# Routed expert tiles in three fp32r terms, with the experts' weights split early or by GpSimd

### Which function is being tuned?

```python
x = x + cross_attention(layernorm(x), ctx, ctx)      # x 512x512, ctx 8192x512, 16 heads
x = x + gated_scan(layernorm(x))
# the last part, where the change acts: 512 tokens, 16 experts, the best 4 of each token
probs = softmax(x @ gate_w.T)
topv, topi = top_k(probs, 4)
topv = topv / sum(topv)
W = zeros(T, E).at[arange(T)[:, None], topi].set(topv)
h = silu(einsum('th,eih->tei', x, w1))               # w1: 16 x 512 x 512
routed = einsum('tei,ehi,te->th', h, w2, W)          # w2: 16 x 512 x 512
shared = (silu(gate) * up) @ shared_down.T
x = x + routed + shared
```

### What was edited?

The products of the routed tiles go from fp32 to three fp32r terms: 12 matmuls where there were 4. Tokens and hidden rows are split as they leave PSUM, the high part by ScalarE, the low part by VectorE. The weights are split in one of three ways. Six experts (3, 5, 7, 9, 11, 13) are split during the projections, one half-expert per chunk by ScalarE and GpSimd, and kept in DRAM in both parts. Expert 1 is split by VectorE. The other nine are copied DRAM to DRAM during the attention, loaded whole, and split by GpSimd in the ring. The ring holds three experts, not four. GpSimd also weighs and adds the returned rows, all 512 tokens at once, and stores the output.

```diff
-RINGW = 4
+RINGW = 3
+EARLY = tuple(range(3, 15, 2))
...
+                for e in range(len(EARLY)):                       # project_gpsimd
+                    for n, w in enumerate((w1T, w2T)):
+                        half = 2 * e + n
+                        wait(eng, expert_lo, half)
+                        eng.dma_start(wraw[WQ][:, :, :], rows(w[EARLY[e], :, :])).then_inc(s_expert_raw, 16)
+                        wait(eng, s_early, 32 * half)
+                        eng.sem_inc(expert_open, 1)
+                        eng.wait_ge(expert_hi, half + 1)
+                        eng.tensor_tensor(wl[WQ][:, :, :], wraw[WQ][:, :, :], wh[WQ][:, :, :].bitcast(F32), ALU.subtract)\
+                           .then_inc(expert_lo, 1)
+                        eng.wait_ge(expert_lo, half + 1)
+                        for part, src in enumerate((wh[WQ], wl[WQ])):
+                            eng.dma_start(early_d[e, part, n, :, :], src[:, :, :].rearrange("p k n -> p (k n)").bitcast(F32))\
+                               .then_inc(s_early, 16)
...
+                    if expert:                                    # ScalarE, chunks 2 to 13 of the projections
+                        eng.wait_ge(s_expert_raw, 16 * (c - 1))
+                        eng.wait_ge(expert_open, c - 1)
+                        eng.activation(wh[WQ][:, :, :], wraw[WQ][:, :, :], ACT.Copy).then_inc(expert_hi, 1)
...
+                def move_expert(e):                               # SyncE, once per head
+                    for n, w in enumerate((w1T, w2T)):
+                        eng.dma_start(w_d[n][bass.ds(e, 1), :, :], w[bass.ds(e, 1), :, :]).then_inc(s_moved, 16)
...
                 def load_expert(e):
-                    for n, w in enumerate((w1T, w2T)):
-                        eng.dma_start(ring[:, e % RINGW, n, :].rearrange("p (k n) -> p k n", n=D), rows(w[e, :, :]))\
-                           .then_inc(s_expert[e % RINGW], 16)
-
+                    if e in EARLY:
+                        for n in range(2):
+                            for part in range(2):
+                                eng.dma_start(ring[:, e % RINGW, part, n, :].bitcast(F32),
+                                              early_d[EARLY.index(e), part, n, :, :]).then_inc(s_expert[e % RINGW], 16)
+                    else:
+                        for n, w in enumerate(w_d):
+                            eng.dma_start(ring[:, e % RINGW, 1, n, :].rearrange("p (k n) -> p k n", n=D).bitcast(F32),
+                                          rows(w[e, :, :])).then_inc(s_expert[e % RINGW], 16)
...
                 eng.wait_ge(pe_out, OUT_Q)
+                eng.wait_ge(pool_bl, NS)
                 load_expert(0)
-                eng.wait_ge(pool_bl, NS)
+                eng.wait_ge(pe_out, OUT_U)
                 load_expert(1)
-                eng.wait_ge(pe_out, OUT_G)
+                eng.wait_ge(pe_out, OUT_D)
                 load_expert(2)
-                eng.wait_ge(pe_out, OUT_U)
-                load_expert(3)
                 eng.wait_ge(dve_table, 2)
                 for e in range(RINGW, NEXP):
                     done = eng.value_load(table[0:1, TILES + e - RINGW:TILES + e - RINGW + 1], min_val=1, max_val=TILES)
...
+            def split_expert(eng, who, e):
+
+                eng.wait_ge(s_expert[e % RINGW], landed(e))
+                for n in range(2):
+                    high, low = ring[:, e % RINGW, 0, n, :], ring[:, e % RINGW, 1, n, :]
+                    eng.tensor_copy(high, low.bitcast(F32)).then_inc(half_hi[who], 1)
+                    eng.wait_ge(half_hi[who], splits[who] + 1)
+                    splits[who] += 1
+                    if n == 1:
+                        wait(eng, expert_here, e)
+                    ins = eng.tensor_tensor(low, low.bitcast(F32), high.bitcast(F32), ALU.subtract)
+                ins.then_inc(expert_here, 1)
...
-                for e in range(NEXP):                             # GpSimd, before the gathers
-                    eng.wait_ge(s_expert[e % RINGW], 32 * (e // RINGW + 1))
-                    eng.sem_inc(expert_here, 1)
+                for e in range(2, NEXP):
+                    if e in EARLY:
+                        eng.wait_ge(expert_here, e)
+                        eng.wait_ge(s_expert[e % RINGW], landed(e))
+                        eng.sem_inc(expert_here, 1)
+                    else:
+                        split_expert(eng, 0, e)
...
+                def add_returned(n):
+                    eng.wait_ge(s_back[n], 16 * TT)
+                    back = returned[n][:, :, :].bitcast(F32)
+                    wait(eng, pool_acc, n)
+                    eng.tensor_tensor(weighted[:, :, :], back, weight[:, :, n:n + 1].to_broadcast([P, TT, D]), ALU.mult)\
+                       .then_inc(pool_weighted, 1)
+                    eng.wait_ge(pool_weighted, n + 1)
+                    eng.tensor_tensor(X[:, :, :], X[:, :, :], weighted[:, :, :], ALU.add).then_inc(pool_acc, 1)
+
+                for n in range(TOPK - 1):
+                    fetch(n)
+                eng.wait_ge(dve_weight, 1)
+                eng.wait_ge(dve_x3, TT)
+                add_returned(0)
+                eng.wait_ge(pool_acc, 1)
+                fetch(TOPK - 1)
+                for n in range(1, TOPK):
+                    add_returned(n)
...
+                def expert_product(bank, at, w, high, low, low_ready, low_count):
+
+                    for part in range(2):
+                        for k in range(KT):
+                            eng.matmul(psum[:, bank, :], high[:, k, :],
+                                       weights_ring[:, bass.ds(at + ((2 * part + w) * KT + k) * D, D)],
+                                       start=(part == 0 and k == 0), stop=False)
+                    eng.wait_ge(low_ready, low_count)
+                    for k in range(KT):
+                        ins = eng.matmul(psum[:, bank, :], low[:, k, :], weights_ring[:, bass.ds(at + (w * KT + k) * D, D)],
+                                         start=False, stop=(k == KT - 1))
+                    return ins
...
+                split_expert(eng, 1, 1)                           # VectorE, before the tiles
```

More of the change, by code:

```diff
@@ L190, in perceiver_program @@
     slot_x = nc.dram_tensor("slot_x", (TILES * P, D), F32, kind="Internal").ap()
+    early_d = nc.dram_tensor("early_scratch", (len(EARLY), 2, 2, P, KT * D), F32, kind="Internal").ap()
     slot_y = nc.dram_tensor("slot_y", (TILES * P, D), F32, kind="Internal").ap()
+    w_d = [nc.dram_tensor(f"w{n + 1}_scratch", (NEXP, D, D), F32, kind="Internal").ap() for n in range(2)]
     with ExitStack() as whole:
@@ L403, in perceiver_program @@
             s_kvst = sem("s_kvst")
+            s_expert_raw = sem("s_expert_raw")
+            expert_open = sem("expert_open")
+            expert_hi = sem("expert_hi")
+            expert_lo = sem("expert_lo")
+            s_early = sem("s_early")
             def project_sync(eng):
@@ L467, in project_gpsimd @@
                 eng.wait_ge(pool_wl, 2)
+                eng.wait_ge(pe_q, KT)
+                eng.wait_ge(const_c, 7)
+                for e in range(len(EARLY)):
[12 more added lines that the diff above has]
+                               .then_inc(s_early, 16)
                 eng.dma_start(wraw[WQ][:, :, :], rows(we)).then_inc(s_we, 16)
@@ L484, in split, with chunk @@
                     eng.activation(chi[:, u, :, :], craw[:, u, :, :], ACT.Copy).then_inc(act_ch, 1)
-                def chunk(i, u, last=False, queries=False):
+                def chunk(i, u, last=False, queries=False, expert=False):
                     c = i * 2 + u
@@ L529, in project_scalar @@
                 with eng.Fori(1, NCH // 2 - 1) as i:
-                    chunk(i, 0)
-                    chunk(i, 1)
+                    chunk(i, 0, expert=True)
+                    chunk(i, 1, expert=True)
+                chunk(NCH // 2 - 1, 0)
                 eng.wait_ge(s_we, 16)
@@ L534, in project_scalar @@
                 eng.activation(AH[:, :, :], wraw[WQ][:, :, :], ACT.Copy).then_inc(we_hi, 1)
-                chunk(NCH // 2 - 1, 0)
                 preload(eng, ACT.Exp)
@@ L699, in perceiver_program @@
             s_empty = sem("s_empty")
+            s_moved = sem("s_moved")
             inverted = sem("inverted")
@@ L782, in step @@
                         store(h - 1, 1 - u)
+                    move_expert(h)
                     if not has_next:
@@ L1126, in perceiver_program @@
             sb3 = alloc(ctx)
-            gate = sb3("gate", [P, KT, T])
-            y = sb3("y", [P, KT, T])
             graw = sb3("graw", [P, KT, NEXP])
@@ L1136, in perceiver_program @@
             r1 = sb3("r1", [P, TT])
-            cmp_ = sb3("cmp", [P, TT, NEXP, NEXP])
-            eq_ = sb3("eq", [P, TT, NEXP, NEXP])
             before = sb3("before", [P, NEXP, NEXP])
@@ L1164, in perceiver_program @@
             xg = sb3("xg", [P, AHEADX, D])
```

(113 more changed lines are left out.)

### What does the profiler show before the change?

How to read it: one execution, slowest core, us unless ns; L and a number is a source line. 1 busy time by engine, 2 the same in 40 slices (tenths; PEclk the granted TensorE clock), 3 DMA queues, 4 the chain that set the end, 5 groups by cost and what they waited for, 6 DMA issues and landing times. The chain is left out here.

```text
span 1699.1 us, 24557 instructions
## 1 busy us (share of the span) xinstructions
PE 1649.5 (97%) x8005; PEld 986.1 (58%) x8005; DVE 953.3 (56%) x1422; ACT 716.3 (42%) x817; POOL 869.1 (51%) x394
## 2 busy tenths in 40 slices
PE   8999999999999999999999999999988799999998
PEld 6788888876454554555545555555434577445443
DVE  4534444447777777777777777777788645000010
ACT  4221112222565556555655655555663321222222
POOL 3020000022988889888988898889896333000030
PEclk9999999999999999999999999999999899999999
DMA  7475566565237333324232423332900335557742
GB/s 266 154 244 203 187 203 207 185 185 163 67 99 269 91 92 85 96 71 109 67 96 76 109 62 96 88 97 62 320 26 0 125 124 198 173 180 254 272 150 74
DMA packets 126138, 238.88 MB, mean 141 GB/s; under 512 B 11056, under 2 KB 43824, under 8 KB 118272
## 3 DMA queue, kind: packets, MB, share of 16 engines
q1 hardware_dynamic: 63248, 159.78, 31.8%
q10 hardware_dynamic: 59904, 68.69, 11.6%
q0 software_dynamic: 2928, 9.64, 1.7%
HBM read 152.08 MB, written 85.98 MB: 140 GB/s over the span
## 5 line engine op out<-in xcount | busy, mean ns | idle before, releaser
L824 POOL TENSOR_TENSOR pool_sum<-pool_sum,prob 128x1024 f32<-128x1024 f32 x304 | 729.3, 2399 | 59.0 <-ACT prob L860 34.4
L1017 DVE TENSOR_REDUCE mx<-psum 128x1 f32<-128x512 f32 x968 | 606.3, 684 | 187.1 <-PE psum L916 185.4
L860 ACT ACTIVATE prob<-psum 128x1024 f32<-128x1024 f32 x512 | 505.4, 1023 | 344.9 <-PE psum L945 332.0
L916 PE MATMUL psum<-ks,qmax 96*128 96x512 f32 x968 | 372.2, 430 | 0.3
L928 PE MATMUL psum<-prob,vh 128*32 128x512 f32 x2048 | 336.1, 600 | 0.1
L928 PE MATMUL psum<-prob,ones 128*32 128x512 f32 x704 | 333.3, 599 | 0.0
L945 PE MATMUL psum<-qexp,ks 98*128 98x512 f32 x1024 | 325.0, 400 | 8.4 <-ACT prob L860 8.4
L916 PEld LDWEIGHTS psum<-ks,qmax 96*128 96x128 f32 x968 | 181.4, 187 | 204.7 <-issue 120.9
L945 PEld LDWEIGHTS psum<-qexp,ks 98*128 98x128 f32 x1024 | 185.2, 189 | 52.8 <-ACT prob L860 19.1
L928 PEld LDWEIGHTS psum<-prob,vh 128*32 128x32 f32 x2048 | 75.8, 109 | 176.1 <-issue 123.2
L471 POOL TENSOR_TENSOR AL<-q_raw,AH 128x2048 fp32r<-128x2048 f32 x1 | 4.6, 4607 | 255.5 <-ACT AH L534 255.5
(11 more groups left out here) (210 smaller groups left out, 1628.8 us busy)
## 6 DMA issues: line engine op xcount, KB each, us to landing
ks<-kh_scratch SPq DMA_DIRECT2D x120, 256.0 KB, 4.0
kh_scratch<-khi ACTq DMA_DIRECT2D x16, 1024.0 KB, 4.3
kl_scratch<-klo ACTq DMA_DIRECT2D x16, 1024.0 KB, 6.3
v_scratch<-vsb ACTq DMA_DIRECT2D x16, 1024.0 KB, 5.1
vh<-v_scratch SPq DMA_DIRECT2D x16, 1024.0 KB, 4.9
ring<-w1T_dram SPq DMA_DIRECT2D x16, 1024.0 KB, 6.2
ring<-w2T_dram SPq DMA_DIRECT2D x16, 1024.0 KB, 9.9
craw<-ctxT_dram SPq DMA_DIRECT2D x15, 1024.0 KB, 5.5
```

What stands on the lines that cost most here:

```text
L824: eng.tensor_tensor(pool_sum[u][:, :, :], so_far, pair, ALU.add).then_inc(pool_added, 1)
L860: eng.activation(prob[:, at:at + 2, :], psum[:, 2 * b:2 * b + 2, :], ACT.Exp)\
L916: ins = eng.matmul(psum[:, bank, :], qmax[n][0:3 * E, qt * P:(qt + 1) * P], ks[n][0:3 * E, kc * CH:(kc + 1) * CH], start=True, stop=True)
L1017: ins = eng.tensor_reduce(mx[:, qt, kc:kc + 1], psum[:, RING[at[2]], :], AX.X, ALU.max)
```

### How long did it take before?

| | before |
|---|---|
| median of three runs | 1700.53 us |
| the profiled execution | 1700.81 us |
| its span | 1699.1 us |
| TensorE matmul busy | 1649.5 us (97%) |
| VectorE busy | 953.3 us (56%) |
| ScalarE busy | 716.3 us (42%) |
| GpSimd busy | 869.1 us (51%) |
| granted TensorE clock, mean share of full speed | 0.988 |
| mean DMA rate | 141 GB/s |

### Faster or slower?

Slower: a run takes 4.5% more time than it did.

The changed kernel took 1777.26 us (median of four runs, 1772.43 to 1781.09) against 1701.06 us of the kernel before beside it. The ratio is 1.0447, with a 95% interval of 1.0419 to 1.0475: slower by 76 us, and above the top of the predicted range (1748).

What follows compares the result with a forecast made beforehand. It took the loop over 31 routed tiles, where TensorE is never idle, as the place the change acts. From 1700.5 us it took 48 saved and added 60, 5 and 3: about 1720 us, range 1692 to 1748.

Steps and rivals of the forecast that it cites:

- the sum: Whole kernel: 1700.5 - 48 + 60 + 5 + 3, about 1720 us.
- The early splits beside the projections: Projections: splitting the early experts there should stay off the path, at a few us together with the copies beside attention.
- A tile would take 6.2 us and 31 tiles save 48 us: Tile loop: two products a tile save 1.54 us, so a tile falls from 7.74 to 6.2 us.
- The price of the new product: Tile loop: 12 fp32r matmuls take 2.83 us, from 28 of that kind in 6.61 us.
- The price of the old one: Tile loop: a product of four fp32 matmuls takes up to 3.60 us.
- Late experts make TensorE wait 55 to 65 us: Tile loop: experts split after landing are ready about 24 us after their load's issue; the waits enter as 60 us.
- my list: Tile loop: experts 2, 6, 8, 10, 12, 14 and 15, over which waits of 55 to 65 us were summed.
- some us in all: Tile loop: TensorE's granted clock may dip after each wait, costing some us in total.
- GpSimd's additions cost 5 us at the end: Tail: adding four returns on GpSimd takes about 9.3 us each, of which 5 us are exposed.
- the copies beside the attention: Attention: the copies should stay off the path, at a few us together with the early splits.
- The way in which it might have ended faster: Tile loop: late experts ready in 17 us, waits about 20, kernel about 1682 us; chance of faster 0.17.

### Why was the prediction wrong, and where it was right?

I predicted 1720 us with a range of 1692 to 1748; the kernel took 1777.26 us against 1701.06. The direction was right, the size was not.

**The main cause.** The time was lost in three steps that split the experts' weights, and not in the products. Without the stores of the early experts' parts the kernel took 1750.15 us; with expert 0 split a few microseconds later 1764.52 us; without GpSimd's split of seven experts in the loop 1726.90 us; with all three edits 1683.89 us, where the kernel before took 1700.65 us beside it (ratio 0.9892, 0.9872 to 0.9911). So the three cost 27.1, 12.7 and 50.4 us, together 93.4 us, and about 17 us of gain is left without them. The third was in the sum, nearly at its price; the first stood there at a few microseconds and the second not at all, and these two make most of the miss.

**The early splits beside the projections should cost a few us: this step failed.** The projections took 31.6 us longer. I had counted engines, and ScalarE and GpSimd do have room there. I had not counted bytes: twelve of the 16 chunks got three more megabytes, one loaded and two stored, and the DMA engines went from 0.59 to 0.90 of their time (199 to 304 GB/s from 100 to 340 us). ScalarE may write the next keys' high part only after the store of the values has landed, and VectorE and TensorE stand behind that. This store landed after 5.1 us in the middle before, and after 8.2 to 14.1 us in the seven chunks from 219 us on, where about 22 of the 31.6 us were lost. With the stores out the DMA share was 0.74, the landing 5.1 us, TensorE's 240 us held 1055 matmuls as before (951 in the changed kernel), and the first exponential came at 415.3 us (413.4 before, 445.0 in the changed kernel). The mean share alone does not make the loss: three chunks ran at 0.96 to 0.98 and lost nothing; there the expert's stores were issued after the values' store and not ahead of it, a reading that no run tests. A second part acts only on top of the traffic: ScalarE works in order and stands in front of the expert's load, for up to 15.8 us. With GpSimd in its place and all bytes kept, 17.5 of the 31.6 us came back. The two overlap, since taking out the stores alone brings back 29.7.

**What I left out altogether: expert 0's split against the layer norm.** GpSimd casts and subtracts from 1422.25 to 1435.41 us, just when VectorE writes the normalized rows. Its four operations took 11.72 us, 1.92 before, and TensorE, which waited for them for 11.1 us, was granted 0.50 of its clock, 1.2 GHz, from 1428 to 1448 us (before, too, the clock fell in this part, to 0.58 over ten microseconds). One wait that puts the split behind the rows brought the 1.92 us back and took 12.7 us off the kernel. The operations do not slow each other in proportion; one stands still while the other runs: an operation on four elements a partition took 1.74 us, to the end of GpSimd's cast, against 0.16, and three of the four that write the rows ended 0.3 us after an operation of GpSimd. The Trainium skill, "SBUF — State Buffer", section "Who interferes with whom", says that VectorE and GpSimd share one pair of ports and that it is an exclusive lock, with VectorE free of it when it has at most one SBUF input and is outside its two-port modes. By that rule, the trace agrees: inside the loop VectorE subtracts an SBUF tile from PSUM beside GpSimd's splits and keeps 0.68 to 0.69 us each.

**A tile would take 6.2 us and 31 tiles save 48 us: right in mechanism, a little too much.** A tile without a wait took 6.37 us against 7.74, which is 42 us over 31 tiles. The price of the new product was right: 2.83 us forecast, 2.85 and 2.72 measured to the start of the next step. The price of the old one was too high: I took the length of its record, 3.60 us, but the records overlap, and from its start to the next step it is 3.44.

**Late experts make TensorE wait 55 to 65 us: right in mechanism, and in the sum partly by luck.** From the issue of a load to the first product with it passed 22.7 us (24 forecast): 9.7 to land, 12.9 to split. The waits for weights sum to 54.1 us. But the single waits are not those forecast. A load is issued when the first product of the next expert is already done, so two experts of one tile each left TensorE 7.2 us of work and not 12.4, and the wait was 15.5 us where 11 was forecast; with three tiles 13.6 us and not 18.6, a wait of 9.3 where 5 was forecast. In return three experts early in the loop waited only 0.5, 2.3 and 3.0 us (one of them, expert 4, was missing from my list). What was too small is what follows a wait. The clock was put at "some us in all"; a first product after a long wait took 5.3 us in place of 3.2, at a granted 0.57 of the clock in the stretch with the wait, and with six such waits that is about 12 us. The loop took 26.0 us longer (42 saved, 54 waited, about 12 for the slow products), where 60 less 48 and a little for the clock stood in the sum. Without the seven splits it took 217.2 us, 26 less than before the change; the waits of 12.3 us that remain are for loads.

**GpSimd's additions cost 5 us at the end, and the copies beside the attention next to nothing: about right.** The rest after the last output copy grew from 7.3 to 10.2 us. The attention took 3.7 us longer, and in the five kernels of the experiments, with the same copies, four times 0.1 to 0.9 and once 3.6. A part that I did not name is the way from the first sent row to the first product, 4.2 us longer; TensorE's wait there for the gathered rows went from 2.3 to 5.8 us, and why stays open.

**The way in which it might have ended faster** asked for an expert ready 17 us after its load's issue. It was ready after 22.7, as the cast took 1.89 us (forecast 2.2) but the load still 9.7.

### What carries over to other kernels?

Work moved beside a stage that has idle engines is not free if its transfers come in the way: take the DMA share of that stage, add the bytes per period, look for a store whose landing some engine waits for, and see what is issued just ahead of it. A preparation on GpSimd belongs where VectorE reads PSUM or rests, not beside a layer norm on the path. A shorter product in a loop that refills its weights shortens the time in which the next weights must be ready, so a serial split behind the load is to be held against the work that is left at the moment of the load's issue with the shortest neighbours, not against the mean.

### What did the runs show of the hardware that I had not expected?

VectorE's layer norm from SBUF to SBUF does not run slower beside GpSimd's casts and subtractions, it stands still: 1.74 us for an operation of 0.16 us, and 11.72 us for four that took 1.92, three of them ending 0.3 us after an operation of GpSimd. Its subtractions from PSUM in the loop kept their 0.68 to 0.69 us.

The landing time of a 1 MB store does not follow the mean busy share of the DMA engines: 5.1 us (median) at 0.59 and at 0.74, 5.4 us in two chunks at 0.97 to 0.98, and 8.2 to 14.1 us in seven chunks at 0.88 to 0.91, where two stores of 1 MB were issued at the same moment or up to 5.8 us ahead of it.

In the changed kernel's loop, after a wait of 4 to 15 us TensorE's first product of twelve matmuls took 5.2 to 5.5 us in place of 3.2, after 3.0 us it took 4.8, and after waits of 0.5 to 2.3 us 3.2; the next one was at its full pace again. Without the late splits, one wait of 1.9 us was followed by eight matmuls in 2.88 us, and waits of 1.2 and 1.4 us by the usual 2.1.
